# Wide output projections: ACT converts a weight piece one block later, and raw pieces are requested after the wide weights

### Which function is being tuned?

```python
# first sublayer, end                      # fifth sublayer, end
ctx = ctx_lat...reshape(B, S, H * K)       out = out...reshape(b, s, NH * HD)
return ctx @ Wo.T                          return out @ w_o
# feed-forward networks, weights
scale = 1.0 / jnp.clip(jnp.mean(jnp.abs(w)), EPS, None)
wq = jnp.clip(jnp.round(w * scale), -1.0, 1.0) / scale
```

### What does the change do?

ACT's conversion of piece i moves from behind block i + 4's high part to behind block i + 5's; DVE's rounding stays where it was. The requests for raw pieces 0 and 1 move from between the ring's weight requests to behind the last of them.

```diff
-                def in_turn(head, part, piece):
+                def in_turn(head, part, piece, lag):
...
                     for n in range(H // 4, 2 * NT):
                         part(n)
-                        if n - H // 4 < PIECES:
-                            piece(n - H // 4)
+                        if 0 <= n - H // 4 - lag < PIECES:
+                            piece(n - H // 4 - lag)
...
                         sp.dma_start(wo[:, h % RING, :], wo_source(h)).then_inc(wo_in[h % RING], 16)
-                        if h == RING + 3:
-                            load(0)
-                            load(1)
+                    load(0)
+                    load(1)
...
-                    in_turn(head, part_high, piece)
+                    in_turn(head, part_high, piece, 1)
...
-                    in_turn(head, part_low_, piece)
+                    in_turn(head, part_low_, piece, 0)
```

### Where does the old version spend its time?

How to read it: one execution, slowest core, us unless ns; L and a number is a source line. 1 busy time by engine, 2 the same in 40 slices (tenths; PEclk the granted TensorE clock), 3 DMA queues, 4 the chain that set the end, 5 groups by cost and what they waited for, 6 DMA issues and landing times. The chain is left out here.

```text
span 1493.3 us, 17164 instructions
## 1 busy us (share of the span) xinstructions
PE 1251.2 (84%) x6258; PEld 933.0 (62%) x6274; DVE 975.9 (65%) x1567; ACT 684.9 (46%) x1198; POOL 452.0 (30%) x348
## 2 busy tenths in 40 slices
PE   5999997899989776999763075999699999798799
PEld 4566663788857664788531042678578887476555
DVE  6777775799964545347659997358665536555456
ACT  3455554688853324402255442722255514544163
POOL 1565564777710012040045672100045510000000
PEclk9999999899999997977877588968799988899899
DMA  5333330324331611010050001000111110235301
GB/s 169 117 129 104 132 129 17 82 66 125 79 127 52 216 49 58 0 36 1 3 202 0 0 1 56 1 29 2 50 43 50 29 43 1 96 127 186 113 1 57
DMA packets 64051, 103.69 MB, mean 69 GB/s; under 512 B 22400, under 2 KB 43232, under 8 KB 58848
## 3 DMA queue, kind: packets, MB, share of 16 engines
q1 hardware_dynamic: 63968, 102.59, 20.8%
HBM read 92.07 MB, written 10.50 MB: 69 GB/s over the span
## 5 line engine op out<-in xcount | busy, mean ns | idle before, releaser
L583 POOL TENSOR_TENSOR roped<-roped,turned 128x512 f32<-128x512 f32 x96 | 125.8, 1325 | 99.0 <-DVE turned L549 99.0
L256 PE MATMUL PS<-ident,HN 128*128 128x128 f32 x192 | 39.2, 348 | 69.8 <-DVE HN L201 49.6
L1796 PE MATMUL PS<-ident,BIG 128*128 128x128 f32 x256 | 36.5, 304 | 72.9 <-DVE BIG L241 71.7
L1796 PEld LDWEIGHTS PS<-ident,BIG 128*128 128x128 f32 x256 | 32.7, 157 | 78.8 <-issue 55.9
L256 PEld LDWEIGHTS PS<-ident,HN 128*128 128x128 f32 x192 | 29.0, 178 | 84.7 <-DVE HN L201 43.2
L1212 POOL MEMSET BIG<- 128x4096 f32 x8 | 28.4, 3589 | 165.8 <-POOLq L860 132.3
L549 DVE TENSOR_TENSOR roped<-PS,rope_q_sb 128x512 f32<-128x512 f32 x96 | 65.6, 684 | 18.2 <-ACT turned L489 12.6
L1783 PE MATMUL PS<-f_w,f_xq 128*128 128x512 bf16 x248 | 62.1, 405 | 10.0 <-ACT f_xq L267 9.0
L1874 ACT ACTIVATE f_hq<-PS,negm 128x512 bf16<-128x512 f32 x64 | 39.6, 689 | 64.9 <-PE PS L1796 64.9
L819 DVE TENSOR_REDUCE nmax<-PS 128x1 f32<-128x257 f32 x128 | 54.4, 425 | 21.3 <-PE PS L719 20.5
L1884 POOL TENSOR_TENSOR BIG<-BIG,f_b 128x2048 f32<-128x2048 f32 x8 | 37.6, 4728 | 99.5 <-DMA f_beta<-in_beta 98.6
(11 more groups left out here) (279 smaller groups left out, 3736.8 us busy)
## 6 DMA issues: line engine op xcount, KB each, us to landing
raw<-in_ffw SPq DMA_DIRECT2D x16, 1024.0 KB, 4.9
xo_raw<-in_ffw SPq DMA_DIRECT2D x8, 1024.0 KB, 6.0
f_w<-ternary SPq DMA_DIRECT2D x4, 2048.0 KB, 10.8
wa_out_raw<-in_ffw SPq DMA_DIRECT2D x8, 1024.0 KB, 5.7
wa_raw<-in_wqk SPq DMA_DIRECT2D x20, 256.0 KB, 2.7
wq_raw<-in_wq SPq DMA_DIRECT2D x16, 256.0 KB, 2.7
kv<-in_ctx SPq DMA_DIRECT2D x32, 128.0 KB, 2.7
kt<-in_ctx SPq DMA_DIRECT2D x64, 64.0 KB, 2.5
```

The source lines that it names most:

```text
L256: last = pe.transpose(PS[:, banks[t % 2], c * P:(c + 1) * P], HN[:, t % 2, c * P:(c + 1) * P], ident[:, :])
L583: added = pool.tensor_tensor(roped[:, h % 2, m, cols], roped[:, h % 2, m, cols], turned[:, m, cols], ALU.add)
L1796: last = pe.transpose(PS[:, f, c * P:(c + 1) * P], hid[:, t, k * P:(k + 1) * P], ident[:, :])
```

### What were the times without the change?

| what | us |
|---|---|
| median of 3 runs (1497.11 to 1505.4) | 1501.13 |
| the profiled execution's own time | 1495.03 |
| its span | 1493.3 |
| PE busy, of the span | 1251.2 |
| L976 ACT, converting a wa_out piece, one of 8 | 2.003 |
| idle time of ACT before those 8, ended by DVE's L1018 | 34.8 |
| DVE's L1015 and L1018 on a wa_out piece, one of 8 each | 1.275 and 1.227 |
| a raw wa_out piece (1 MB), from issue to landing, median | 5.7 |

### What happened to the run time?

The kernel now needs 2.7% less time.

The kernel takes 1460.17 us (median of 4 runs, 1455.76 to 1461.27) against 1499.49 us for the kernel before (median of 4 runs: the three given above and one more): a ratio of 0.9733 with a 95% interval of 0.9698 to 0.9768, so 35 to 45 us less.

A forecast was written before the change was run, and what follows sets the result against it. PE was taken as bound by ACT and DVE waiting on each other in blocks with pieces, plus late ring weights. 12.2 + 13.8 + 6.8 = 32.8 us, less 2 for stalls, gave 1470 us, range 1460 to 1481.

The forecast's parts named there:

- the ring of waits between ACT and DVE: Blocks with pieces: ACT converts only after DVE's rounding, DVE waits 3.02 us for the high part; nearly all 26 us returns.
- 13.8 us too much in the first stage and 12.2 in the second: Ends of blocks 2 to 12: 68.2 and 66.6 us, against 54.4 at the pace without pieces.
- the size of the start: Starts of both stages: moving 2 MB behind the last ring weights saves PE waits of 4.69 and 2.08 us, 6.8 together.
- residual stalls: Allowance for stalls remaining after the change: 2 us taken off the summed gain of 32.8 us.
- The way it might have ended slower: Raw buffers free later; with 10 us landing DVE blocks low parts, pairs take 15.1 us, total about 1510; slower: chance 0.02.

The follow-up runs named there:

- the lag alone: Against the kernel before, only ACT's conversion one block later, raw pieces 0 and 1 still requested between the ring's weights: 1468.36 us, ratio 0.9809.

### Why was the prediction right in its mechanism, and short in the start?

The main cause of the gain is that the ring of waits between ACT and DVE is gone, which gave 26.0 of the 37.7 us read from the traces. Before, ACT converted a piece as soon as DVE had rounded it, ahead of the next block's high part, and DVE rounded the next piece behind that block's low part, which needs the high part: one engine stood while the other worked, and a pair of blocks with pieces took 14.6 us where PE needs 10.9. The timeline of ACT in the kernel before shows one such pair, from 1327.37 to 1341.98:

```profile
1327.37 1.04 ACT L970 ACTIVATE wa_out_part<-BIG 128x1024 fp32r<-128x1024 f32 x1
1333.36 2.00 ACT L976 ACTIVATE wa_out_tern<-wa_out_raw,negm 128x2048 bf16<-128x2048 f32 x1 [4.94 <-DVE wa_out_raw L1018]
1335.27 1.04 ACT L970 ACTIVATE wa_out_part<-BIG 128x1024 fp32r<-128x1024 f32 x1
1340.07 2.00 ACT L976 ACTIVATE wa_out_tern<-wa_out_raw,negm 128x2048 bf16<-128x2048 f32 x1 [3.75 <-DVE wa_out_raw L1018]
1341.98 1.04 ACT L970 ACTIVATE wa_out_part<-BIG 128x1024 fp32r<-128x1024 f32 x1
```

The prediction read this from the trace and counted 13.8 us too much in the first stage and 12.2 in the second, 26 together, for the ten blocks from the end of block 2 to the end of block 12. That came out in full: 68.24 to 54.40 and 66.58 to 54.40 us. Of the 13.8 us, 1.6 were a block at a lower granted clock in that one execution, as told at the end; the prediction counted them with the ring without having seen them. With the lag alone the kernel took 1468.36 us, 28.6 less than before, with the same 54.40 us for the ten blocks. With the whole change, but DVE's rounding moved back by a block too, it took 1483.96 us, and ten blocks took 66.58 and 66.94 us again. It is the distance between rounding and converting that counts, not the conversion's place.

The step that failed is the size of the start, the time from the first weight head on ACT to the end of block 2. The prediction said "That adds 6.8 us", from the two waits of PE that the rows showed, 4.69 us for a weight in the first stage and 2.08 us in the second. The starts became 8.3 and 3.4 us shorter, 11.7 together. With only the requests for the raw pieces moved the kernel took 1482.52 us, 13.5 less than before, and the starts became 8.2 and 3.1 us shorter. Two things were left out. The first is a smaller wait for a ring weight, of 0.76 us, ahead of the long one. The second, and larger, is what PE did after a wait: the clock. The stretches of the kernel before in the first stage (columns: the stretch and its length; busy time and count of instructions of PE, PEld, DVE, ACT and POOL, where PEld is PE's weight loads; the granted clock; the busy share of the DMA engines; GB/s):

```profile
429.10:438.20 9.10, 8.24 (x20) 3.29 (x20) 7.06 (x13) 6.82 (x11) 0.00 (x0) 1.00 0.67 220
438.20:444.00 5.80, 1.10 (x2) 0.31 (x3) 2.27 (x3) 0.71 (x2) 0.00 (x0) 0.84 1.00 396
444.00:449.00 5.00, 5.00 (x6) 2.15 (x7) 1.27 (x2) 1.19 (x2) 0.00 (x0) 0.50 0.23 87
449.00:451.30 2.30, 2.30 (x7) 0.98 (x6) 0.11 (x1) 0.00 (x0) 0.00 (x0) 1.00 0.00 0
```

PE ran at 1.00 (2.4 GHz), idled for 4.69 us (in the second stretch, whose mean is 0.84), ran the next 5 us at 0.50 (1.2 GHz), and then at 1.00 again. The timeline of its weight loads in the same kernel shows the price, 0.85 us from one to the next and then 0.43:

```profile
444.99 0.34 PEld L937 LDWEIGHTS PS<-wo,wv 128*128 128x128 f32 x1 [0.52 <-issue]
445.84 0.34 PEld L937 LDWEIGHTS PS<-wo,wv 128*128 128x128 f32 x1 [0.52 <-issue]
...
449.56 0.19 PEld L937 LDWEIGHTS PS<-wo,wv 128*128 128x128 f32 x1 [0.24 <-issue]
449.99 0.19 PEld L937 LDWEIGHTS PS<-wo,wv 128*128 128x128 f32 x1 [0.24 <-issue]
```

Here PE folds each head's weight with a second one, two matmul records a head. About six of these records at 0.42 us too much are 2.5 us, which with 4.69 and 0.76 make 8.0 of the 8.3. The Trainium skill's "TensorE: Matmul & The Clock Gate", in the section "What's actually happening", says that an idle array drops to half its clock and that activity releases it; the 0.50 after the wait agrees. After the change these folds run with no break, and the granted clock is 1.00 from the first to the last:

```profile
428.10:437.00 8.90, 8.79 (x22) 3.80 (x22) 6.89 (x13) 6.66 (x11) 0.00 (x0) 1.00 0.70 210
437.00:441.90 4.90, 4.90 (x12) 2.00 (x11) 3.54 (x6) 2.07 (x4) 0.00 (x0) 1.00 0.96 324
```

In the second stage PE's wait inside block 1 went from 2.08 to 0.38 us, which is 1.7 of the 3.4. The matmuls behind it make up the other 1.7: before, the ninth of them started 3.64 us after the first, in a stretch at a mean granted clock of 0.54; after the change, 1.91 us.

The 2 us that the prediction took off its gain for residual stalls were not needed: after the change PE has no idle time in the ten blocks of either stage. So about 31 us were forecast; 37.7 are read from the two starts and the two times ten blocks, of which the ten blocks are 26.0; the medians differ by 39.3. The predicted range held the measured 1460.17 us only at its lower edge of 1460.

The way it might have ended slower, raw buffers that come free so late that DVE stands waiting in front of low parts, was a right reading of a tight place that didn't close: after the change a raw piece landed 5.5 us after its request in the median, where the prediction's slower case had 10. (Its 1510 us for that case don't follow from its rows: 0.5 us more for each of eight pairs would be 4 us.) DVE did wait for raw pieces in both stages, as a piece of the timeline of the changed kernel shows:

```profile
474.35 1.29 DVE L1014 TENSOR_SCALAR xo_raw<-xo_raw,wscale 128x2048 f32<-128x2048 f32 x1 [1.60 <-DMA xo_raw<-in_ffw]
475.67 1.23 DVE L1017 TENSOR_SCALAR xo_raw<-xo_raw 128x2048 f32<-128x2048 f32 x1
476.97 1.22 DVE L989 TENSOR_TENSOR xo_part_low<-BIG,xo_part 128x1024 fp32r<-128x1024 f32 x1
```

ACT had ended the high part of this block at 476.94, so the low part at 476.97 was not late at all: the wait for the raw piece was taken from time in which DVE would have waited for ACT. In both stages the blocks kept their 5.44 us.

### What carries over to other kernels?

Where two engines take turns on side work and on the parts of the main work, look for waits that point both ways: A idle for B and B idle for A in the same blocks, as the 34.8 us of ACT in a stage and the 3.02 us of DVE in a block did here. Such a ring costs the sum of both engines' work, though each has spare time: here 14.6 us a pair of blocks, about the 6.1 us of ACT and the 8.8 of DVE together. Let the consumer take what the producer made one block earlier, and the two no longer add up: each was under PE's 10.9 us, which then set the pace. And keep early requests for later data out of the queue in front of what PE needs next; when a PE wait is priced, look also at the granted clock behind it.

### What did the runs show of the hardware that was not expected?

A wait of PE of about the same length didn't always cost clock. In the first stage of the kernel before, the 2.19 us wait in front of block 12 was followed by a stretch at a granted clock of 0.76, in which that block took 7.2 us from its first matmul to the next block's; with only the requests moved, and so with the same order of ACT and DVE, the same wait was 2.18 us long, the clock stayed at 1.00, and the block took 5.5 us. This is the 1.6 us between 68.24 and 66.63 us for the ten blocks of these two kernels. In that same execution of the kernel before, the stretches behind the 2.19 us waits in front of blocks 8 and 10 ran at 1.00 too. The stretches, first of the kernel before (behind the wait of block 10, then of block 12) and then of the one with the later requests alone:

```profile
515.20:520.60 5.40, 5.40 (x24) 4.34 (x24) 2.34 (x3) 2.96 (x2) 0.00 (x0) 1.00 0.57 211
...
530.00:537.10 7.10, 7.10 (x25) 5.64 (x25) 1.94 (x3) 0.00 (x0) 0.00 (x0) 0.76 0.00 0
```

```profile
522.00:529.60 7.60, 5.73 (x25) 4.80 (x26) 3.56 (x4) 1.41 (x2) 0.00 (x0) 1.00 0.17 69
```

What decides between the two wasn't settled here: there is one profiled execution of each kernel.
